# Keys summed from their PSUM banks, bands scaled on two engines, and a tile table made by running sums

## The edit

Keys: ScalarE now makes only khi, as the masked high part (scale by the mask column, bias bmask, which GpSimd makes once), and VectorE's `join_keys` adds bank, bias and khi in one operation. The keys go through four banks. VectorE spreads bands 2 and 3 and ScalarE's `bands` spreads bands 0 and 1, each by a scaling with one tensor operand. `join_keys(0)` and the memset of Kb2 move into slot 15 of the last batch, `join_keys(1..3)` ahead of the table, and `join_keys(4..7)` behind it. All 32 fills of xs are issued by SyncE. In the table, the sum over lower experts is five shifted additions of 32 elements and a copy, in place of a 32 x 32 comparison, product and reduction. Two scratch tiles share memory with others.

```diff
--- before.py
+++ after.py
@@ -61,6 +61,7 @@
 XPAIRS, YPAIRS = 6, 3
 KV_EVERY, KV_FIRST = 3, 1
 KV_BANKS = (7, 5)
+KEY_BANKS = (7, 5, 6, 4)
 KV_KINDS = ("values", "tail_values")
 XB0, YB0 = 12, 6
 SHIFTED = (0, 1, 7, 13, 19)
@@ -181,6 +182,7 @@
         wk1 = sb("wk1", [D, NG * P])
         wv1 = sb("wv1", [D, NG * P])
         bqk1 = sb("bqk1", [P, 2, NG])
+        bmask = sb("bmask", [P, 2, NG])
         bv1 = sb("bv1", [1, NG * P])
         gamma = sb("gamma", [P, D])
         beta = sb("beta", [P, D])
@@ -253,10 +255,10 @@
         rix = ssb("rix", [P, QT, 8], U32)
         rif = ssb("rif", [P, QT, 8])
         roh = ssb("roh", [P, QT, K0, E0])
-        rtmp = ssb("rtmp", [P, QT, K0, E0])
+        rtmp = ctxT.rearrange("p (t k e) -> p t k e", t=QT, k=K0)
         rmask = ssb("rmask", [P, QT + 1, E0], BF16)
         rsum = ssb("rsum", [P, 2, QT])
-        rpos = ssb("rpos", [P, QT, E0])
+        rpos = rbi
         s_ctx.close()
 
 
@@ -275,6 +277,7 @@
         tn = psb("tn", [P, 4, E0])
         tni = psb("tni", [P, E0], I32)
         tpast = psb("tpast", [P, 2, E0])
+        tscan = psb("tscan", [P, 3, 2 * E0])
         ttab = psb("ttab", [P, 4])
         tabi = psb("tabi", [1, 2, P], I32)
         with ExitStack() as key_ctx:
@@ -287,7 +290,6 @@
         h0 = psb("h0", [P, 2, 2, I0])
         hT0 = psb("hT0", [I0, 2, 2 * P])
         y0 = psb("y0", [P, YB0, D])
-        tbelow = psb("tbelow", [P, 2, E0, E0], BF16)
         tsel = psb("tsel", [P, NT * K0, E0])
         w0h = psb("w0h", [D, E0 * 2 * I0], F32R)
         with ExitStack() as raw_ctx:
@@ -375,7 +377,7 @@
             var0 rs0 shifts_ready xn0_ready bias_added tails prep_ps prep_read index_ready index_out tab_f tab_split tab_ready
             t2_ready oh_in0 oh_in1 oh_in2 oh_in3 oh_in4 oh_tail oh_main g_ps g_ev pt_ps pt_used vv_used sc_in sc_exp
             coef_ready vw_ready comb_done post_ps post_read var1 rs1 xn1_ready scored mask_ready rows_made
-            tables_made fill_out yrows_made table_ready columns_turned tile_in0 tile_in1 tile_in2 tile_in3 tile_in4 tile_in5
+            tables_made fill_out k_high table_ready columns_turned tile_in0 tile_in1 tile_in2 tile_in3 tile_in4 tile_in5
             x0_ps x0h_ready x0l_ready gu_ps s0_ready h0_ready hT0_ps hT0_ready y0_ps y0_ready tile_out0 tile_out1 tile_out2
             zeros_made tailsp k_ps k_ev v_ps v_ev kbd_ready gathered0 gathered1 gathered2 gathered3 gathered4 gathered5 scattered0 scattered1 scattered2 x2_ready var2 rs2 xn2_ready side_ps side_read
             qf_ready mx_ps mx_used nm_ready s_a s_b s_c e_a e_b e_c ot_ps ot_ev
@@ -484,7 +486,7 @@
                 sp.dma_start(x0[:, i % XB0, :], xs[bass.ds(rows4[i % 4], P)]).then_inc(s["tile_in%d" % (i % XB0 // 2)], 16)
 
             sp.wait_ge(s["tables_made"], 1)
-            for e in range(0, E0 // 2, 4):
+            for e in range(0, E0, 4):
                 _, rows = nc.values_load_multi_w_load_instructions(efilli[0:1, e:e + 4], [mybir.EngineType.SP], min_val=0, max_val=XS_ROWS - P)
                 for row in rows:
                     sp.dma_start(xs[bass.ds(row, P)], nil[:]).then_inc(s["fill_out"], 16)
@@ -553,6 +555,8 @@
                         pool.tensor_copy(irowb[:], irow[:]).then_inc(s["consts_made"], 1)
                         pool.tensor_copy(upperb[:], upper[:]).then_inc(s["consts_made"], 1)
                         pool.memset(onesb[:], 1.0).then_inc(s["consts_made"], 1)
+                        for i in range(2):
+                            pool.tensor_scalar(bmask[:, i], bqk1[:, i], pcol[:, 3 + i:4 + i], None, ALU.mult).then_inc(s["consts_made"], 1)
                     pool.wait_ge(s["xn0_ready"], b + 1)
                     rows = XR[:, b * QT:(b + 1) * QT]
                     pool.tensor_tensor(rows, rows, bo[:].unsqueeze(1).to_broadcast([P, QT, D]), ALU.add).then_inc(s["bias_added"], 1)
@@ -601,7 +605,7 @@
             for b in range(B):
                 pool.tensor_copy(ctailp[:, b].rearrange("p (j r) -> p j r", j=GH),
                                  cx[:, b, P + 1:P + 33].unsqueeze(1).to_broadcast([D, GH, 32])).then_inc(s["tailsp"], 1)
-            pool.wait_ge(s["yrows_made"], 1)
+            pool.wait_ge(s["tables_made"], 3)
             for j in range(YB0 // 2):
                 pool.wait_ge(s["tile_out%d" % j], 16 * (PAIRS // YPAIRS))
 
@@ -728,13 +732,23 @@
                     act.activation(v0[:], prep_bank(b, "off")[0:HK], ACT.Identity, bias=bcol[0:HK, 1:2]).then_inc(s["prep_read"], 1)
 
             def keys(i):
+                if i == 0:
+                    act.wait_ge(s["consts_made"], 9)
                 act.wait_ge(s["k_ps"], i + 1)
                 for j in range(2):
                     g = 2 * (i % 2) + j
-                    src, bias = PS[:, KV_BANKS[i % 2], j * 256:j * 256 + M], bqk1[:, 1, g:g + 1]
-                    act.activation(ktmp[:, i, j, :], src, ACT.Identity, bias=bias)
-                    last = act.activation(khi[:, i, j, :], src, ACT.Identity, bias=bias)
-                last.then_inc(s["k_ev"], 1)
+                    last = act.activation(khi[:, i, j, :], PS[:, KEY_BANKS[i % 4], j * 256:j * 256 + M], ACT.Identity,
+                                          bias=bmask[:, 1, g:g + 1], scale=pcol[:, 4:5])
+                last.then_inc(s["k_high"], 1)
+
+            def bands(i):
+                b, gs_ = i // 2, slice(i % 2 * 2, i % 2 * 2 + 2)
+                act.wait_ge(s["k_ev"], i + 1)
+                for j in range(2):
+                    mine = pcol[:, 8 + j:9 + j]
+                    act.mul(Kbd[:, b, gs_, j, 0:M], ktmp[:, i], mine)
+                    last = act.mul(Kb2[:, b, gs_, 32 * j:32 * j + M - P], ktmp[:, i, :, P:M], mine)
+                last.then_inc(s["kbd_ready"], 1)
 
             def post(b, n):
                 if n == 9:
@@ -805,14 +819,11 @@
                     act.wait_ge(s["experts0_in"], 32 * EXPERT_LOADS)
                     act.copy(w0h[:, cols], w0r[:, cols]).then_inc(s["experts0_high"], 1)
 
-            keys(3)
-            act.wait_ge(s["tables_made"], 1)
-            for e in range(E0 // 2, E0, 4):
-                _, rows = nc.values_load_multi_w_load_instructions(efilli[0:1, e:e + 4], [mybir.EngineType.Activation], min_val=0,
-                                                                   max_val=XS_ROWS - P)
-                for row in rows:
-                    act.dma_start(xs[bass.ds(row, P)], nil[:]).then_inc(s["fill_out"], 16)
-                keys((e - E0 // 2) // 4 + 4)
+            for i in range(3, 2 * B):
+                keys(i)
+                bands(i - 3)
+            for i in range(2 * B - 3, 2 * B):
+                bands(i)
 
             act.preload_act_table_set("silu_and_others")
 
@@ -1066,6 +1077,19 @@
                                     prep_bank(b, "dxT")[:, 0:QT * HK].rearrange("p (t n h) -> p n t h", t=QT, n=NG * NK)).then_inc(s["prep_read"], 1)
                     dve.wait_ge(s["prep_read"], prep_use(b, "dxT") + 1)
 
+            def join_keys(i):
+                dve.wait_ge(s["k_high"], i + 1)
+                for j in range(2):
+                    g = 2 * (i % 2) + j
+                    last = dve.scalar_tensor_tensor(out=ktmp[:, i, j, :], in0=PS[:, KEY_BANKS[i % 4], j * 256:j * 256 + M],
+                                                    scalar=bqk1[:, 1, g:g + 1], in1=khi[:, i, j, :].bitcast(F32), op0=ALU.add, op1=ALU.add)
+                c.link(last)
+                b, gs_ = i // 2, slice(i % 2 * 2, i % 2 * 2 + 2)
+                for j in range(2, GH):
+                    dve.tensor_scalar(Kbd[:, b, gs_, j, 0:M], ktmp[:, i], pcol[:, 8 + j:9 + j], None, ALU.mult)
+                    last = dve.tensor_scalar(Kb2[:, b, gs_, 32 * j:32 * j + M - P], ktmp[:, i, :, P:M], pcol[:, 8 + j:9 + j], None, ALU.mult)
+                last.then_inc(s["k_ev"], 1)
+
             def post(b, n):
                 rows = XR[:, b * QT:(b + 1) * QT]
                 if n == 11:
@@ -1076,6 +1100,9 @@
                     norm_stats(c, NB, rows, "var1")
                 if b == B - 1 and n in (10, 15):
                     dve.wait_ge(s["experts0_high"], HIGH_PIECES)
+                    if n == 15:
+                        dve.memset(Kb2[:].bitcast(F32), 0.0)
+                        join_keys(0)
                     for i in range(2):
                         cols = piece((n == 15) * 2 + i, LOW_PIECES)
                         dve.tensor_tensor(w0l[:, cols], w0r[:, cols], w0h[:, cols].bitcast(F32), ALU.subtract).then_inc(s["experts0_low"], 1)
@@ -1192,16 +1219,18 @@
                     post(b, n)
 
 
-            ntile, skip, ends = tn[:, 1, :], tn[:, 2, :], tn[:, 3, :]
-            c.tick(dve.tensor_tensor(tbelow[:, 0], irow[:, 0:E0].unsqueeze(1).to_broadcast([P, E0, E0]),
-                                     irow[:, 0:E0].unsqueeze(2).to_broadcast([P, E0, E0]), ALU.is_le))
+            for i in range(1, 4):
+                join_keys(i)
```

(32 more changed lines are left out.)

## The computation

```python
x = x + L0_xattn(ctx, ctx, layernorm(x), mask)     # sampled (deformable) attention, 16 heads, 5 points
x = x + L0_ffn(layernorm(x))                       # 32 experts, top 4 of sigmoid scores + bias, F = 96
x = x + L1_xattn(layernorm(x), ctx, ctx)           # dense attention, 16 heads of 8
x = x + L1_ffn(layernorm(x))                       # Sinkhorn routing, 8 experts, top 2, F = 512

# L1_xattn, where the keys come from
q = einsum('bsd,hdk->bhsk', queries, Wq) + bq[None, :, None, :]
k = einsum('bsd,hdk->bhsk', keys, Wk) + bk[None, :, None, :]
v = einsum('bsd,hdk->bhsk', values, Wv) + bv[None, :, None, :]
probs = softmax(einsum('bhsk,bhtk->bhst', q, k) / sqrt(8))

# L0_ffn, where the tile table comes from
_, topk_ids = top_k(sigmoid(x @ gate_w.T) + e_bias, 4)
```

## Baseline

| what | value |
|---|---|
| time, median of 3 | 1007.36 us (1004.09 to 1007.74) |
| profiled execution | 1003.26 us, span 1001.4 us |
| mean granted TensorE clock | 0.813 |
| busy: PE, DVE, ACT, POOL | 660.0, 629.3, 427.4, 382.4 us |
| POOL indirect stores to xs (L581) | x64, 79.6 us, mean 1243 ns |
| ACT fills of xs from nil (L814), SP fills (L490) | x16 and x16, 64 KB each |

### One profiled run, no edit

The page is one execution under the profiler, slowest core; times in us unless marked ns, Lnnn a source line. Parts: engine busy times, 40 slices in busy tenths (PEclk is TensorE's granted clock), DMA queues, the critical chain, the costliest instruction groups (busy, mean ns, idle before and its releaser), DMA issues.

```text
span 1001.4 us, 14185 instructions
## 1 busy us (share of the span) xinstructions
PE 660.0 (66%) x3945; PEld 408.8 (41%) x3975; DVE 629.3 (63%) x1572; ACT 427.4 (43%) x914; POOL 382.4 (38%) x345
## 2 busy tenths in 40 slices
PE   5696796787658450677787555777862222899991
PEld 2242352343224240477651322433431111687881
DVE  3778998878948877257533543887754667343443
ACT  2574866666748331344441313443541010343443
POOL 2313223544351388100016887183521000665641
PEclk9797998788978755799985677999995555899996
DMA  5786876553645022244423311000002000111115
GB/s 134 243 275 213 283 239 188 176 182 135 195 163 185 5 82 79 77 127 121 118 79 121 123 43 37 1 17 0 11 11 95 1 0 0 44 41 40 44 33 136
DMA packets 82470, 102.52 MB, mean 102 GB/s; under 512 B 11287, under 2 KB 66013, under 8 KB 82014
## 3 DMA queue, kind: packets, MB, share of 16 engines
q1 hardware_dynamic: 58334, 79.72, 25.2%
q0 software_dynamic: 6592, 13.51, 4.8%
q10 hardware_dynamic: 17472, 8.39, 2.9%
HBM read 81.92 MB, written 19.66 MB: 101 GB/s over the span
## 4 chain that ended last, share of the span: by engine, by line
PE 36%; DVE 27%; issue 12%; POOL 7%; ACT 6%; DMA 6%; another core or an unknown queue 4%; SPq 2%; ACTq 0%; DVEq 0%; POOLq 0%
POOL xs L581 4%; PE PS L1943 4%; DMA oh<-index 3%; DVE oh L1162 3%; PE PS L1921 3%; PE PS L1926 3%; PE PS L1753 2%; PE PS L1655 2%; PE PS L1650 2%; PE PS L1934 2%; DVE nmx L1297 2%; PE PS L1664 2%; PE PS L1745 1%; PE PS L1852 1%
## 5 line engine op out<-in xcount | busy, mean ns | idle before, releaser
L613 POOL DMA_INDIRECT yb<-ys,yrow x64 | 61.2, 956 | 138.5 <-DMA ys<-y 116.3
L581 POOL DMA_INDIRECT xs<-xn,row x64 | 79.6, 1243 | 32.2 <-issue 18.6
L1162 DVE TENSOR_SCALAR oh<-oh,pcol 128x2048 bf16<-128x2048 bf16 x80 | 74.6, 932 | 22.4 <-DMA oh<-index 21.2
L576 POOL TENSOR_TENSOR vv<-vv,coef 128x1280 f32<-128x1280 f32 x16 | 44.2, 2763 | 103.1 <-DVE coef L1146 92.6
L1650 PE MATMUL PS<-oh,T 128*128 128x512 bf16 x210 | 65.8, 419 | 25.0 <-ACT oh L770 19.9
L1655 PE MATMUL PS<-oh,T 128*32 128x512 bf16 x960 | 76.1, 424 | 0.3 <-issue 0.3
L679 POOL DMA_INDIRECT xg<-xrows,tok x39 | 37.5, 961 | 101.3 <-DVE tok L1488 89.7
L1664 PE MATMUL PS<-ident,gs 128*128 128x128 f32 x320 | 58.2, 310 | 22.7 <-ACT vv L791 17.6
L769 ACT ACTIVATE oh<-oh,pcol 128x512 bf16<-128x512 bf16 x80 | 57.7, 722 | 14.7 <-DMA oh<-index 14.7
L783 ACT COPY gs<-PS 128x512 f32<-128x512 f32 x80 | 46.0, 575 | 38.8 <-PE PS L1655 23.0
L1664 PEld LDWEIGHTS PS<-ident,gs 128*128 128x128 f32 x320 | 37.5, 153 | 61.2 <-issue 54.6
(11 more groups left out here) (366 smaller groups left out, 1774.6 us busy)
## 6 DMA issues: line engine op xcount, KB each, us to landing
oh<-index SPq DMA_DIRECT2D x80, 512.0 KB
oh<-index SPq DMA_DIRECT2D x80, 128.0 KB
x<-xs SPq DMA_DIRECT2D x96, 64.0 KB, 2.0
ys<-y ACTq DMA_DIRECT2D x48, 128.0 KB, 2.2
w0r<-in_w SPq DMA_DIRECT2D x8, 384.0 KB, 5.6
xs<-nil SPq DMA_DIRECT2D x8, 256.0 KB
wg1r<-in_wg SPq DMA_DIRECT2D x1, 2048.0 KB
wu1r<-in_wu SPq DMA_DIRECT2D x1, 2048.0 KB
```

The costliest lines, as they stand in the source:

```text
L576: pool.tensor_tensor(v, v, w, ALU.mult).then_inc(s["vw_ready"], 1)
L581: pool.indirect_dma_start(xs[:], bass.IndirectOffsetOnAxis(ap=row0[:, QT * b + t, k:k + 1], axis=0), xn1[:, b % 2, t, :], None).then_inc(s ...
L613: pool.indirect_dma_start(yb[:, b % 2, t, k, :], None, ys[:], bass.IndirectOffsetOnAxis(ap=yrow0[:, QT * b + t, k:k + 1], axis=0))\
L1162: dve.tensor_scalar(main, main, pcol[:, 0:1], None, ALU.is_equal).then_inc(s["oh_main"], 1)
```

## Measured

Run time went up by 0.83%.

The changed kernel takes 1015.46 us in the median (14 runs) against 1007.34 us for the kernel before in the same series (14 runs): a ratio of 1.0083, interval 1.0062 to 1.0103. It is slower by about 8 us, outside the forecast range. Its profiled execution took 1019.79 us, with a span of 1018.0 us. Two runs of the changed kernel that took 1026 us at a lower clock are left out of the ratio.

The account below looks back on a forecast made before the run. The fills, all on SyncE, were to end last before the row loads, landing near 399 us instead of the stores' 402.1 us; that gain of about 3 us, handed on to the end, gave 1004 us, range 998 to 1011.

Parts of the forecast that it names:

- what the key loop did to the stores: GpSimd's indirect row stores ahead of the first expert stage: 0.97 us undisturbed, 1.91 us beside VectorE's two-tensor key loop.
- the stores' gain: GpSimd's indirect row stores end 6 to 7 us earlier, near 395 us with landing; about 3 us of it is kept.
- The seven stretched stores: Seven GpSimd stores beside VectorE's key loop are each stretched by 0.94 us, 6.6 us in all.
- the tile table: Two 1024-element steps of the old tile table stretch two more GpSimd stores, by an estimated 1.7 us.
- 1 to 2 us of stretch expected to be left: Stretch of GpSimd's stores remaining after the change, with key sum reading one PSUM operand and band work halved: 1 to 2 us.
- which of the three ends last: Of stores, zero fills and key bands ahead of the first expert stage, the fills end last, landing near 399 us.
- the delay ahead of it: SyncE's first fill comes some 1.5 us later than 369.03 us, behind a memset and one key sum.
- the pace of the fills: SyncE issues the 32 fills as eight groups at 3.5 us, ending near 397 us and landing near 399 us.
- the other side of the forecast: SyncE's fills keep 4.8 us a group, end near 406 us, land near 408; kernel 1013 us; slower given 0.14.

Follow-up runs that it names:

- the second profile of the changed kernel: The changed kernel with no edit, timed again beside the kernel before on another chip: 1009.85 us against 1004.55 us, ratio 1.0058.

## Review

### Why the prediction was wrong

**The main cause.** The expert stage can start only when GpSimd's indirect stores, the zero fills and the key bands are all done. The change made the stores end 10.6 us earlier, mostly by taking away what had spaced them, VectorE's two-operand key loop. Stores that follow each other every 1.26 us beside a run of fills slow the issuing of the fills: for some 16 us SyncE's small instructions went forward in steps of about 0.70 us. So the fills, all on SyncE now, were issued over 39.4 us, where they take 26.3 us with the last 16 stores held back until they have landed. The last was issued at 409.2 us, and the first row load went from 403.7 to 412.3 us. The kernel lost 8 us (ratio 1.0083, and 1.0058 when timed again on another chip). With a pause of about half a microsecond ahead of each of the last 16 stores and nothing else altered, the fills took 26.5 us, the first row load came 55.5 us after the first of the last 32 stores, where the changed kernel took 66.3 us and the kernel before 57.8 us, and the ratio to before was 0.9982 (0.9944 to 1.002). That all 32 fills are on one engine is the other half of the price: with half of them back on ScalarE both queues still showed the slow steps, but the ratio was 1.0023 (0.9982 to 1.0064). Neither is enough alone: with all fills on SyncE and the old key loop left in place the ratio was 1.0015 (0.9991 to 1.0038).

**Right: what the key loop did to the stores.** The prediction read that stores beside the loop took 1.91 us instead of 0.97 us, and that single-operand scalings and a sum from PSUM would free them. They took 0.95 to 1.12 us after the change. This agrees with the Trainium skill, GPSIMD Engine Reference, Specifications, which has GpSimd's SBUF interfaces shared with VectorE for instructions with two SBUF inputs. The same row names VectorE's 2-port modes as well. The float32 scalings have one tensor input, and beside them a store grew by 0.16 us at most. But they and GpSimd do get in each other's way: where memsets stood between the stores as pauses, a scaling of 308 elements that met one took 0.57 to 0.89 us instead of 0.38 us (timelines of GpSimd and VectorE with the pauses).

```profile
386.93 0.54 POOL L587 MEMSET pause<- 128x512 f32 x1
387.07 0.57 DVE L1092 TENSOR_SCALAR Kbd<-ktmp,pcol 128x308 fp32r<-128x308 f32 x1
```

That agrees with the row if the scalings run in such a mode, which the trace does not name.

**Right in kind, small in size: the stores' gain.** Forecast 6 to 7 us, measured 10.6 us. The seven stretched stores (6.6 us) and the tile table (1.8 us) came out as priced, but of the 1 to 2 us of stretch expected to be left only 0.3 us was there. Two terms were missed: a w0l subtraction that had stretched one store to 3.75 us now stretched another to 1.91 us, and the second of the last 32 stores took 0.96 us instead of 2.57 us. The latter need not be the change's, as that store took 0.98 us also in the kernel before with only the fills moved. Against this, the last batch's stores waited 1.4 us longer for their row numbers.

**Right: which of the three ends last, and the delay ahead of it.** The fills were named as the last to end, with a first fill 1.5 us later; it came 1.1 us later, at 370.15 us. The bands ended at 395 us and cost nothing.

**Wrong: the pace of the fills.** This is the step that failed. The prediction took 3.5 us for a group of four fills, from the row loads that go out when no stores are under way, and so put the last fill near 397 us and its landing near 399 us. That is the right price in quiet: with the stores held back the 32 fills took 26.3 us, 3.5 us from one group to the next. It is the wrong one beside dense stores, where they took 39.4 us, 5.4 us from group to group in the mean and 12.2 us at worst, and landed at 410.8 us. The mean of 4.8 us a group that the kernel before already showed for SyncE's 16 fills was kept only for the other side of the forecast, without asking where it came from. It is no even rate: from group to group the trace of the kernel before has 3.3, 6.5 and 4.7 us, and the long one has the same steps of 0.70 us, at a time when the stores came every 1.28 to 1.5 us (SyncE's queue and GpSimd, before):

```profile
378.79 0.70 SPq L490 DMA_DIRECT2D xs<-nil  x1
...
376.27 0.97 POOL L581 DMA_INDIRECT xs<-xn,row  x1 [0.30 <-issue]
377.55 1.22 POOL L581 DMA_INDIRECT xs<-xn,row  x1 [0.30 <-issue]
```

Whether the two queues side by side added to it there is not shown. The term was a rate that depends on what the change itself removes. The prediction took the stores' gain and the fills' rate as independent, and they are not.

**The named other side.** The prediction's strongest way to a loss, the fills keeping 4.8 us a group, put the last fill near 406 us and the time at 1013 us; measured were 409 us and 1015.46 us. It came near in size but gave no reason for the rate, and being slower was given a chance of 0.14.

**Not the cause.** The new key work: in the kernel before, with none of it, all fills on SyncE and the key loop held back so that stores came every 1.28 us, the slow steps returned and the fills took 35.7 us (one execution). Whether the new key work has a part in the 3.7 us from there to 39.4 us is open. Later stages: the second profile of the changed kernel has the row loads 8.4 us late and a span only 6.0 us longer.

**Open.** What in the chip carries the slowing from GpSimd's stores to the instructions of the other engines was not settled, nor what the fills themselves contribute to it. The Trainium skill, SBUF — State Buffer, in "SBUF: two separate sides", tells of another direction: VectorE in a 2-port mode holding up DMAs that GpSimd describes, while those of ScalarE and SyncE run at full speed. The stores of 1.91 us here are GpSimd held up by VectorE too, though beside operations with two SBUF inputs. And the issue of DMAs on SyncE and ScalarE was itself held up here, with the stores of GpSimd: five fills in 16 us, and twenty with the stores spaced.

### What to carry to other kernels

When a change frees an engine off the main chain, ask what its slowness had been spacing, and price the rates of its neighbours under the new density, not in quiet. A mean that is worse than the sum of its parts, such as 4.8 us for a group that takes 3.4 us elsewhere, is to be read instruction by instruction before work is moved onto that queue. Where dense indirect stores run beside many small DMA issues, a short pause between the stores can be worth more than the time it costs.

### What the runs showed of the hardware

With an indirect store from GpSimd every 1.26 to 1.28 us beside fills issued from SyncE, small instructions of SyncE, and of ScalarE where it issued fills too, went in steps of about 0.70 us until about 3 us after the last store began (2.7 to 3.5 us in the traces). The steps did not begin at once: in the changed kernel, with the first fill issued at 370.2 us, they are unbroken from 376.4 us. VectorE then got its own result up to 4.8 us late. With stores every 1.78 us there were no such steps, nor with the stores held back. ScalarE's operations, once started, kept their times (0.54 to 0.55 us for a scaling of 308 elements), and VectorE's grew by at most about 0.2 us (a scaling of 308 elements from 0.38 to 0.50 us).
